# Weight binarization in a selective-scan and feed-forward kernel: loads one chunk ahead on ScalarE's queue, chunks emitted per group

### What is the reference?

```python
def layer(x):                        # x: (16, 2048, 2048), float32
    xn = layernorm(x)
    return x + attn(xn) + ffn(xn)

def attn(x):                         # selective scan, 16 states per channel
    xz = einsum('btd,rd->btr', x, W_xproj)
    delta_r, B_mat, C_mat = split(xz, [128, 16, 16])
    delta = softplus(einsum('btr,dr->btd', delta_r, W_dt) + b_dt)
    dA = exp(delta[..., None] * -exp(A_log))
    Bu = delta[..., None] * B_mat[:, :, None, :] * x[..., None]
    # over time: h = dA_t * h + Bu_t;  y = sum(h * C_t, axis=-1)
    return y + x * D_param

def ffn(x):                          # up_weight (8192, 2048), down_weight (2048, 8192)
    hidden = relu(einsum('bsd,hd->bsh', x, sign(up_weight)) * up_scale)
    return einsum('bsh,dh->bsd', hidden, sign(down_weight)) * down_scale * output_scale
```

### What does the change do?

Loads and stores of the chunks are issued from ScalarE's queue instead of SyncE's. The load of chunk i+1 is issued ahead of the wait for chunk i, so that two loads may be in flight (`prep["ld"]` counts loads, `prep["sg"]` signs). The wait for slot i-2 before a load falls away, since ScalarE has itself waited for that sign. `emit_downgroup` asks only for the chunks up to those of its own group, where it asked for all 256.

```diff
--- before.py
+++ after.py
@@ -182,7 +182,7 @@
         inc(SC.copy(wdt_sb[:, :], stg[:, 0:2048]), s_s); m["wdtcast"] = s_s.n
 
         PREP_TOTAL = 256
-        prep = {"i": 0}
+        prep = {"sg": 0, "ld": 0}
         pm_sign = {}
 
         def prep_src(p):
@@ -199,30 +199,34 @@
             return (dnw_d[h2 * 16 + dc, :, ci * 1024:(ci + 1) * 1024],
                     scr_dn[h2 * 16 + dc, :, ci * 1024:(ci + 1) * 1024])
 
+        def _prep_load(i):
+            src, _ = prep_src(i)
+            slot = i % 2
+            inc(SC.dma_start(stg[:, slot * 1024:(slot + 1) * 1024], src),
+                s_pl[slot], 16)
+
         def prep_pump(nchunks):
             for _ in range(nchunks):
-                i = prep["i"]
+                i = prep["sg"]
                 if i >= PREP_TOTAL:
                     return
-                prep["i"] = i + 1
-                src, dst = prep_src(i)
+                while prep["ld"] < min(i + 2, PREP_TOTAL):
+                    _prep_load(prep["ld"])
+                    prep["ld"] += 1
+                prep["sg"] = i + 1
+                _, dst = prep_src(i)
                 slot = i % 2
-                wait(SY, "sy", s_s, pm_sign.get(i - 2, 0))
-                if i < 2:
-                    wait(SY, "sy", s_s, m["wdtcast"])
-                inc(SY.dma_start(stg[:, slot * 1024:(slot + 1) * 1024], src),
-                    s_pl[slot], 16)
                 wait(SC, "s", s_pl[slot], 16 * (i // 2 + 1))
                 wait(SC, "s", s_sw[slot], 16 * (i // 2))
                 inc(SC.sign(sgn[:, slot * 1024:(slot + 1) * 1024],
                             stg[:, slot * 1024:(slot + 1) * 1024]), s_s)
                 pm_sign[i] = s_s.n
-                wait(SY, "sy", s_s, pm_sign[i])
-                inc(SY.dma_start(dst, sgn[:, slot * 1024:(slot + 1) * 1024]),
+                wait(SC, "s", s_s, pm_sign[i])
+                inc(SC.dma_start(dst, sgn[:, slot * 1024:(slot + 1) * 1024]),
                     s_sw[slot], 16)
 
         def prep_pump_until(n):
-            while prep["i"] < n:
+            while prep["sg"] < n:
                 prep_pump(1)
 
         def prep_ready(eng, ename, p_end):
@@ -319,7 +323,7 @@
         def emit_downgroup(k, q, dc):
             widx = (k * 4 + q) * 16 + dc
             seq = 80 * k + q * 16 + dc
-            prep_pump_until(PREP_TOTAL)
+            prep_pump_until(q * 64 + 32 + (dc + 1) * 2)
             wait(SY, "sy", s_dng, widx - 1)
             prep_ready(SY, "sy", q * 64 + 32 + (dc + 1) * 2)
             h2, ch = q // 2, q % 2
```

### What did one profiled run look like?

How to read it: one execution, slowest core, us unless ns; L and a number is a source line. 1 busy time by engine, 2 the same in 40 slices (tenths; PEclk the granted TensorE clock), 3 DMA queues, 4 the chain that set the end, 5 groups by cost and what they waited for, 6 DMA issues and landing times.

```text
span 10956.5 us, 72532 instructions; the slowest of 8 cores (10928.1 to 10956.5 us)
## 1 busy us (share of the span) xinstructions
PE 4692.8 (43%) x18176; PEld 1932.6 (18%) x18176; DVE 7625.6 (70%) x7267; ACT 2882.5 (26%) x4151; POOL 5501.3 (50%) x2948
## 2 busy tenths in 40 slices
PE   2100002652466245642565256624664356525652
PEld 0000001221122112211222122201221122212221
DVE  2300003887688858885888678885888588858887
ACT  3211112321323222322232132313232223223221
POOL 2200002665566646664666466664666466646665
PEclk7555556876788667875787578866887677757876
DMA  3344443221122122211222112202221122111221
GB/s 112 114 134 129 127 127 109 98 69 52 61 90 95 34 73 74 98 64 60 73 89 68 65 54 97 82 29 77 80 99 52 65 73 94 64 62 62 89 68 52
DMA packets 255822, 880.08 MB, mean 80 GB/s; under 512 B 29296, under 2 KB 29552, under 8 KB 242992
## 3 DMA queue, kind: packets, MB, share of 16 engines
q1 hardware_dynamic: 255408, 875.44, 25.0%
HBM read 774.66 MB, written 100.66 MB: 80 GB/s over the span
## 4 chain that ended last, share of the span: by engine, by line
DVE 46%; issue 17%; DMA 14%; POOL 12%; ACT 5%; PE 3%; DVEq 1%; SPq 1%; ACTq 0%; POOLq 0%
DVE h L678 24%; POOL Bu L646 11%; DVE y L400 6%; DMA stg<-dnw 6%; DVE y L412 5%; DMA stg<-upw 5%; DVE y L414 3%; ACT sgn L217 2%; DVE y L350 2%; DMA x_t<-x 2%; DVE u L615 2%; DVE w L371 1%; DVEq L138 1%; POOL w L371 1%; DMA out<-out_t 1%
## 5 line engine op out<-in xcount | busy, mean ns | idle before, releaser
L646 POOL TENSOR_TENSOR Bu<-u,bct 128x512 f32<-128x512 f32 x2048 | 2943.0, 1450 | 5404.8 <-DVE u L615 4107.1
L678 DVE TENSOR_TENSOR_SCAN h<-dA,h,Bu 128x512 f32<-128x512 f32 x2048 | 3796.9, 1869 | 562.9 <-POOL Bu L646 562.2
L299 PE MATMUL ps_hid<-xn_d,wup 128*128 128x512 bf16 x8192 | 2285.1, 445 | 3576.7 <-ACT hid L315 3129.5
L635 ACT ACTIVATE dA<-delta,negA 128x512 f32<-128x512 f32 x2048 | 1470.8, 721 | 5700.4 <-DVE h L678 5671.6
L371 POOL TENSOR_TENSOR w<-h,bct 128x1024 f32<-128x1024 f32 x896 | 2609.1, 2912 | 0.0
L334 PE MATMUL ps_dn<-hid,wdn 128*128 128x512 bf16 x8192 | 1996.4, 404 | 1335.4 <-DVE y L350 1097.2
L299 PEld LDWEIGHTS ps_hid<-xn_d,wup 128*128 128x128 bf16 x8192 | 888.7, 111 | 4954.9 <-issue 4326.4
L615 DVE TENSOR_TENSOR u<-delta,xn_d 128x512 f32<-128x512 f32 x256 | 174.9, 683 | 2059.6 <-ACT delta L596 2059.6
L334 PEld LDWEIGHTS ps_dn<-hid,wdn 128*128 128x128 bf16 x8192 | 827.5, 103 | 2481.0 <-issue 1662.1
L400 DVE TENSOR_TENSOR y<-y,w 128x512 f32<-128x512 f32 x512 | 844.6, 1650 | 57.3 <-DVE h L689 3.5
L403 DVE TENSOR_TENSOR y<-y,w 128x512 f32<-128x512 f32 x512 | 597.4, 1167 | 55.0 <-DVE y L400 2.3
(11 more groups left out here) (46 smaller groups left out, 1725.4 us busy)
## 6 DMA issues: line engine op xcount, KB each, us to landing
wup<-scr_up SPq DMA_DIRECT2D x512, 512.0 KB, 4.2
wdn<-scr_dn SPq DMA_DIRECT2D x512, 512.0 KB, 4.4
x_t<-x SPq DMA_DIRECT2D x96, 1024.0 KB, 6.4
stg<-upw SPq DMA_DIRECT2D x128, 512.0 KB, 4.2
stg<-dnw SPq DMA_DIRECT2D x128, 512.0 KB, 4.9
scr_up<-sgn SPq DMA_DIRECT2D x128, 256.0 KB, 2.3
scr_dn<-sgn SPq DMA_DIRECT2D x128, 256.0 KB, 3.5
out<-out_t SPq DMA_DIRECT2D x128, 256.0 KB, 2.4
```

What stands on the lines that cost most here:

```text
L299: instr = TE.matmul(ps_hid[:, (gidx % 2) * 512:(gidx % 2 + 1) * 512], wup[:, (gidx % 2) * 2048 + dk * 128:(gidx % 2) * 2048 + (dk + 1) * 128],
L635: inc(SC.activation(dA_t[:, aslot * TT:(aslot + 1) * TT], dslot, AF.Exp, scale=negA[:, ncol:ncol + 1]), s_s)
L646: inc(PO.tensor_tensor(Bu_t[:, aslot * TT:(aslot + 1) * TT], u_t[:, pslot * TT:(pslot + 1) * TT], bct[:, nl * TT:(nl + 1) * TT], ALU.mult) ...
L678: inc(VE.tensor_tensor_scan(h_t[:, hslot * TT:(hslot + 1) * TT], dA_t[:, aslot * TT:(aslot + 1) * TT], Bu_t[:, aslot * TT:(aslot + 1) * TT ...
```

### How long did it take before?

| | before |
|---|---|
| median of 3 runs | 10966.23 us (10958.25 to 10979.48) |
| profiled execution, time | 10957.5 us |
| profiled execution, span of the slowest core (core 2) | 10956.5 us |
| VectorE (DVE) busy | 7625.6 us, 70% of the span |
| GpSimd (POOL) busy | 5501.3 us, 50% |
| TensorE matmuls (PE) busy | 4692.8 us, 43% |
| ScalarE (ACT) busy | 2882.5 us, 26% |
| signs of the weights (L217, ACT) | 256 x 1056 ns |

### What did the forecast say?

Weight preparation was taken to bound the whole core where the change acts. Waits of 294 + 231 = 525 us replace 1361 us, saving about 836; steps 0 to 5 save 78: 10966 - 914 = 10050 us, range 9930 to 10190.

### Did it help?

New time over old: 0.924, so faster.

| | before | after |
|---|---|---|
| median | 10964.60 us (8 runs, 10958.25 to 10979.97) | 10136.18 us (8 runs, 10128.52 to 10138.58) |
| ratio to before | | 0.924, 95% interval 0.923 to 0.9251 |
| span of the slowest core | 10956.5 us (core 2) | 10131.3 us (core 6) |
| VectorE busy | 7625.6 us | 7627.9 us |
| last sign of the weights starts | 1804.6 us | 1739.9 us |

The kernel takes 828 us less; the prediction was 10050 us (range 9930 to 10190), a saving of 914 us.

What follows compares the result with a forecast made beforehand.

Steps and rivals of the forecast that it cites:

- loading one chunk ahead: In weight preparation on ScalarE: two chunks share one load wait, a pair costs 7.0 us, or 3.5 us a chunk.
- asking for chunks as groups need them: Six chunks after each step, 28 at steps 6, 12, 18; a block's VectorE wait falls from 24 to 11 us.
- nothing else would change: After preparation ends: no change, since a tile of 1170 us keeps VectorE busy for 954 us.
- ScalarE's chunks held VectorE up only through delta: Between 437 and 1806 us: chunks queued ahead of delta on ScalarE leave VectorE idle for 1361 us.
- a load's wait of 5.2 us: Per chunk on ScalarE before: 1135.5 / 220 = 5.2 us waiting for its load, beside a sign of 1.056 us.
- 525 foretold: VectorE's remaining wait in place of the 1361 us halt: 294 plus 231 us, a saving of about 836.
- three bursts of 28 chunks: Steps 6, 12 and 18: 84 chunks x 3.5 = 294 us, uncovered.
- 21 blocks of chunks: The other 130 chunks spread over about 21 steps, each waiting 11 us: 231 us.
- Steps 0 to 5: The first six steps, six chunks each: 13 us saved per step, 78 us together.
- a chunk before for 6.4 us: On ScalarE in the halt before: 1369 / 214 = 6.4 us a chunk, sign and load wait.
- the first down group ask for all 214: At step 6 before: the first down group puts all remaining 214 chunks into ScalarE's queue ahead of delta.
- The way to the other side that the prediction named: Two loads slow each other, chunk stays 6.4 us, steps cover nothing, late relus add 3.6 us: about 11040 us; slower 0.03.

### Why was the prediction right, and what was off?

Before the change, ScalarE had 214 chunks of weight signs in its order ahead of the delta of step 6, and VectorE stood still for 1361 us until that delta came. The prediction said that loading one chunk ahead would cut a chunk to about half, that asking for chunks as groups need them would hide part of the rest under the steps, and that nothing else would change. The experiments bear this out.

- **The main cause is the look-ahead.** With the look-ahead alone taken out of the changed kernel it took 10832 us, only 127 us less than before: the look-ahead is worth 696 us there. With it, and chunks still all emitted at step 6, the kernel went from 10958.7 to 10330.6 us, 628 us less (this kernel has loads and stores on ScalarE's queue too). A chunk of 128x1024 fell from 6.2 us (one load, sign and store after another) to 3.65 us.
- **The second cause is on-demand emission.** Alone, it took the kernel to 10740.6 us, 218 us less: part of the chunks then hides under the scans and adds of the steps. The two savings add up to 846 us, and the whole change saved 828.
- **That ScalarE's chunks held VectorE up only through delta was right.** VectorE's wait for delta fell from 2059.6 to 1233.4 us, by 826 us, and the time by 828; VectorE's busy time and the later tiles (8158 us before, 8152 after) did not move.
- **The issuing queue is not where the gain comes from.** With the loads issued from SyncE again and all else as changed, the kernel took 10084.2 us, 46 us more saved than by the change; with both loads and stores on ScalarE but no look-ahead it saved 127 us, where the same emission on SyncE saved 218. The prediction gave the queue no term; the runs put the loads' move at a loss of 46 us with look-ahead, and the move of both at a loss of 91 without. The Trainium skill says in "DMA: Bandwidth & Descriptors", section "Issuing engines are not separate DMA queues", that transfers started by different engines run on the same 16 DMA engines and that another issuer saves only the sequencer's time for starting them. These runs agree that the chunk did not become cheaper by it: chunks took 3.7 us with the loads on ScalarE and 3.6 with them on SyncE. What the queue did change is what a load stands behind: on ScalarE's queue, the work of the step. The move of the stores was not tried by itself.
- **Mis-sized: the cost of a chunk and the steps that already have other work on ScalarE.** The prediction took a load's wait of 5.2 us from a trace with one load in flight, and from it 3.5 us a chunk; with two in flight a load of the step-6 burst took 5.9 us to land (median; 4.9 before), and a chunk 3.7. From step 6 to the end of the preparation (the last sign of the weights) the waits for delta came to 605 us against 525 foretold. The three bursts of 28 chunks (steps 6, 12 and 18), with the block of six ahead of each, took 362 us (foretold 327), and 20 other steps 243. Foretold were 198 for these (18 at 11 us), since the prediction counted 21 blocks of chunks, and 23 waits of VectorE had chunks ahead of them. Of the 20, 17 wait 10.2 us on average, even less than the 11 foretold; steps 15 to 17, in which ScalarE also works on the next tile's statistics or the broadcasts of the second half, wait 70 us together. Steps 0 to 5 saved 56 us (208 to 152), not 78. Together 80 + 22 us were missed; 14 us came back, as the waits after the preparation fell from 490 to 477 us, over half of it one wait of 7.5 us at step 16 that now falls inside the preparation. That leaves the 88 us between 914 foretold and 826 found. Two readings of the prediction were off without moving this sum: it took a chunk before for 6.4 us, dividing the halt by 214 chunks where the stretch holds 220 signs (6.2 us), and it had the first down group ask for all 214, where the up groups of step 6 ask for 28 of them.
- **The way to the other side that the prediction named did not come:** two loads in flight were to slow each other until a chunk stayed at 6.4 us, with nothing hidden by the steps. They did slow each other (5.9 us to land instead of 4.9), but a chunk gained 2.5 us all the same, and the core's DMA engines, busy 46% of the halt at 127 GB/s, were busy 78% of a burst at 211 GB/s. And the steps hide work: on-demand emission gained its 218 us at an unchanged cost of a chunk.

### What carries over to other kernels?

When an engine executes in the order of emission, bulk work emitted ahead of a critical instruction halts everything behind it: read the halt's length, divide it by the number of pieces that the stretch really holds, and see whether a piece is work or wait. Here a piece was 1.06 us of work and 5.2 us of a load's wait, so a second load in flight was worth about three times what spreading the pieces was (628 against 218 us, or 696 against 194 when the other is already there). Size such a load by a trace with as many in flight as the new kernel has, look for steps in which the engine already has other work, and look for every place that asks for pieces early: the bursts that the up groups ask for still stand for 362 of the 605 us that VectorE waits for delta from step 6 to the end of the preparation.

### What did the runs show of the hardware?

With two chunks in flight on each of the eight cores (load 512 KB, store 256 KB each), a core moved 211 to 218 GB/s with its DMA engines 78% busy, against 127 GB/s and 46% with one; a store took a median of 3.4 to 4.2 us to land (up and down weights, over the preparation) instead of 2.3 to 3.5, and 5.7 us with the loads issued from SyncE's queue and the stores from ScalarE's. There, in the first burst, the signs waited mostly for stores (60 of 71 us), a chunk stayed at 3.6 us, and the core moved 223 GB/s with its DMA engines 72% busy. Whether bandwidth or the two slots sets that figure was not tried.
